# Expert outputs added by an accumulating scatter onto layer 1's x in DRAM, in place of choice rows that VectorE weighs and sums

## The chip, the cores and the metric

The kernel is written for one core of one Trainium2 chip. The metric is the device time of one execution in microseconds, the median over repeated runs; lower is better. A profiled execution gives a trace of every engine: TensorE (PE, with PEld for its weight loads), VectorE (DVE), ScalarE (ACT), GpSimd (POOL) and SyncE (SP), whose DMA queue is called SPq.

## What is computed

Four layers are applied one after another to x, 4 x 256 tokens of 256 channels. Each is `x = x + ffn(cond(x, ...))`. Only layer 1 matters here: a mixture of eight experts, each token sent to two of them. `C` below is `Ce`, an expert's output for a hidden state that has only its bias.

```python
def _L1_ffn_ref(x, rw1, rw2, w1, b1, w2, b2):
    logits = _gelu(x @ rw1) @ rw2
    probs = jax.nn.softmax(logits, axis=-1)
    wgt, idx = jax.lax.top_k(probs, TOP_K)
    E = w1.shape[0]
    out = jnp.zeros_like(x)
    for e in range(E):
        Ye = _gelu(x @ w1[e] + b1[e]) @ w2[e] + b2[e]
        Ce = _gelu(b1[e]) @ w2[e] + b2[e]
        for k in range(TOP_K):
            mask = idx[..., k] == e
            active = jnp.any(mask).astype(x.dtype)
            term = jnp.where(mask[..., None], Ye, Ce)
            out = out + active * wgt[..., k:k + 1] * term
    return out
...
x = x + _L0_ffn_ref(_L0_cond_ref(x, ...), ...)
x = x + _L1_ffn_ref(_L1_cond_ref(x, ...), ...)
x = x + _L2_ffn_ref(_L2_cond_ref(x, ...), ...)
x = x + _L3_ffn_ref(_L3_cond_ref(x, ...), ...)
```

The input of the experts is not x but `cond(x)`, so x of layer 1 itself is only added to.

## The kernel before

Tokens lie in 8 tiles of 128 (`x[:, i]`), which most of the program takes as four pairs, p = 0 to 3. Each engine has its own program, written out by hand in the order in which it runs; semaphores order the engines against each other. There is no planner.

**Layer 1.** The 2048 choices (two for each token) are sorted into 23 tiles of 128 slots (`TILES`), each tile of one expert; slots that stay empty are padding. VectorE makes the tables: `rowi` (L1200), the token row that a slot reads, and `rowo` (L1216), the row that it writes. For this, sixteen 128x46 matmuls (L1798) multiply `in_slot` with `holds`. `top` holds the two probabilities of each token (L1220). For each tile j, TensorE does `up_tile(j)` (L1787), `x_transpose(j + 1)` (L1817) and `down_tile(j - 1)` (L1827); ScalarE does the GELU (L648), copies the input and the expert's weights (L632, `copy_w1`), and copies the output of the tile into one of two buffers `yo` (L657, `store_yo`). GpSimd gathers the next inputs out of `token_rows` (L425) and scatters each output (L440) into `choice_rows`, a DRAM tensor with a row for every choice: the first choices of all tokens, then the second. A scatter is issued when its `yo` is ready and the scatter before it has landed; `store_yo(j)` waits for the scatter of tile j - 2. Expert weights are loaded by SP (L316, L318) into a ring of three; experts 0 to 2 are asked for as soon as x of layer 0 is complete.

Beside the tiles, VectorE sweeps the decay recurrences of the later layers (`late_ratio(n)`, n = 4 to 7, L959 to L978), which first write `scr` and then `ratio`.

**From layer 1 to layer 2.** When the last two scatters have landed, SP and ScalarE load the choice rows back (L332, L726), two loads of 256 KB for each pair, into `yr`, and SP loads the experts' bias outputs into `cb` (L326), which the first slot of each expert had scattered there. TensorE multiplies gates with `cb` (`bias(p)`, L1876), two matmuls for each pair. VectorE then does `combine(p)`:

```python
ve.tensor_tensor(pair(x, p), pair(x, p), ps[bias_banks[p]][:], ALU.add)
for i in (2 * p, 2 * p + 1):
    link(ve.scalar_tensor_tensor(x[:, i], yr[0][:, i], top[:, 0, i:i + 1], x[:, i], ALU.mult, ALU.add))
    ve.scalar_tensor_tensor(x[:, i], yr[1][:, i], top[:, 1, i:i + 1], x[:, i], ALU.mult, ALU.add)
```

`x_to_channels(p)` (L1886) transposes the summed x, ScalarE takes its sigmoid (L730), VectorE multiplies it (`scale_y2`, L1300) and splits it (`rest_y2`, L1307), and layer 2 starts: `gate_up_l2` (L1899), silu (L751), the gate product (`gate_l2`, L1315), `down_l2` (L1909), the sum onto x (`add_l2`, L1321). `keep_clock(bank, n)` (L1632) issues n matmuls whose results are not used.

**Layer 3's bias rows.** GpSimd splits them into bf16 parts (`bias_term(0)` to `(4)`) between the last five scatters; VectorE permutes them into `b1t` (L1280) just ahead of `combine(0)`. They are needed by the first matmuls of layer 3.

## Time and profile before

| | us |
|---|---|
| median of 3 runs | 409.18 |
| lowest, highest | 408.15, 409.41 |
| the profiled execution | 409.45 |
| its span in the trace | 407.7 |

The profiled execution is 0.27 us above the median; 1.75 us of it lie around the span. Its engines were busy for 373.4 (PE), 337.3 (DVE), 287.7 (ACT) and 90.2 us (POOL). The granted clock of TensorE was 0.982 of full speed over the span.

A timeline row reads: start, duration, engine, line, operation, output<-input, shapes, and in brackets the engine's idle time before it and what ended that. Times in rows are from the start of the span. Rows of the chain of waits read: start, duration, what. One fp32 matmul of the program stands as two records in the trace.

### The profile page before, as it was taken

The numbers are of one execution on the slowest core, as the hardware profiler recorded it, in microseconds if no ns is written. First come the engines' busy times: TensorE is split into PE (matmuls) and PEld (weight loads), VectorE is DVE, ScalarE is ACT, GpSimd is POOL, SyncE is SP. The second block draws the span as 40 slices with busy tenths as digits, with TensorE's granted clock in tenths as the row PEclk, the third lists the DMA queues.
The fourth block names the chain that finished last, engine by engine and source line by source line (L and its number), as shares of the span: only waits on it lengthen the run. The fifth ranks groups of instructions, "written<-read, shape, count | busy, mean of one in ns | idle before, by whom it ended". The sixth has DMA issues, their size and how long they took to land.

```text
span 407.7 us, 7150 instructions
## 1 busy us (share of the span) xinstructions
PE 373.4 (92%) x2549; PEld 316.7 (78%) x2549; DVE 337.3 (83%) x495; ACT 287.7 (71%) x513; POOL 90.2 (22%) x107
## 2 busy tenths in 40 slices
PE   3899895979889999999999999999998989999885
PEld 1898471758767899999999999999985888878453
DVE  4999978899867999999999970998405787999986
ACT  5999997897967398677575766767443554869873
POOL 4000210000030225352534512436530000000000
PEclk9999998899996999999999999999999999999999
DMA  7800000000077676211350488480005100000002
GB/s 264 279 2 2 1 0 2 0 2 0 2 240 278 237 241 205 82 41 40 104 181 27 154 261 322 119 270 26 27 27 174 47 2 0 2 0 2 0 29 77
DMA packets 22642, 38.41 MB, mean 94 GB/s; under 512 B 2072, under 2 KB 17064, under 8 KB 22480
## 3 DMA queue, kind: packets, MB, share of 16 engines
q1 hardware_dynamic: 17120, 24.98, 18.1%
q0 software_dynamic: 2480, 6.95, 5.2%
q10 hardware_dynamic: 3008, 6.03, 4.2%
q8 instruction: 21, 0.34, 0.3%
q14 instruction: 13, 0.11, 0.1%
HBM read 32.83 MB, written 5.11 MB: 93 GB/s over the span
## 4 chain that ended last, share of the span: by engine, by line
PE 67%; DVE 13%; ACT 13%; issue 4%; DMA 2%; SPq 0%; ACTq 0%; DVEq 0%
PE bank L1787 20%; PE bank L1827 20%; PE bank L1620 8%; PE bank L1909 3%; PE bank L1658 2%; PE bank L1899 2%; DVE big L1315 1%; PE bank L1676 1%; PE bank L1817 1%; DMA v<-in_kT 1%; DVE scr L905 1%; ACT big L497 1%; ACT big L492 1%; DMA g<-choice_rows 1%; ACT big L765 1%
## 5 line engine op out<-in xcount | busy, mean ns | idle before, releaser
L1827 PE MATMUL bank<-big,yT 128*128 (+1 forms) x368 | 83.6, 380 | 0.0
L648 ACT ACTIVATE yT<-bank,big 128x128 f32<-128x128 f32 x176 | 50.0, 368 | 41.9 <-PE bank L1787 39.4
L1827 PEld LDWEIGHTS bank<-big,yT 128*128 128x128 f32 x368 | 68.0, 190 | 8.7 <-issue 0.4
L392 POOL TENSOR_TENSOR small<-small 128x2 f32<-128x2 f32 (+1 forms) x9 | 9.6, 1071 | 164.2 <-DVE small L1350 71.0
L440 POOL DMA_INDIRECT choice_rows<-yo,rowo x23 | 31.0, 1350 | 59.3 <-ACT yo L657 42.9
L425 POOL DMA_INDIRECT xg<-token_rows,rowi x22 | 30.7, 1395 | 49.4 <-PE bank L1817 28.0
L1632 PE MATMUL bank<-zeros,identb 128*128 128x512 bf16 x103 | 27.5, 415 | 6.9 <-POOL identb L388 6.1
L1787 PE MATMUL bank<-ygT,w3T 128*128 128x128 f32 x256 | 30.2, 276 | 0.6 <-ACT ygT L638 0.6
L1787 PEld LDWEIGHTS bank<-ygT,w3T 128*128 128x128 f32 x256 | 29.8, 192 | 1.1 <-issue 0.7
L1787 PEld LDWEIGHTS bank<-ygT,big 128*128 128x128 f32 x256 | 29.8, 192 | 0.7 <-issue 0.4
L1787 PE MATMUL bank<-ygT,big 128*128 128x128 f32 x256 | 30.1, 275 | 0.0
L1899 PE MATMUL bank<-y2r,qgu 128*128 128x256 f32 x192 | 25.8, 290 | 1.4 <-ACT big L751 0.7
L975 DVE RECIPROCAL scr<-scr 128x1024 f32<-128x1024 f32 x4 | 26.2, 6553 | 0.1
L1787 PEld LDWEIGHTS bank<-ygT,y 128*128 128x128 f32 x224 | 26.0, 192 | 0.3
L1899 PEld LDWEIGHTS bank<-y2r,qgu 128*128 128x128 f32 x192 | 24.0, 191 | 2.9 <-ACT big L751 1.1
L1787 PE MATMUL bank<-ygT,y 128*128 128x128 f32 x224 | 26.1, 275 | 0.0
L1632 PEld LDWEIGHTS bank<-zeros,identb 128*128 128x128 bf16 x103 | 10.2, 105 | 19.2 <-POOL identb L388 6.1
L1658 PE MATMUL bank<-big 128*128 128x512 bf16 x64 | 17.3, 409 | 7.6 <-DVE big L1046 7.5
L1909 PE MATMUL bank<-scr,big 128*128 128x256 f32 x96 | 22.5, 384 | 1.6 <-DVE big L1315 1.6
L1909 PEld LDWEIGHTS bank<-scr,big 128*128 128x128 f32 x96 | 17.6, 190 | 4.3 <-issue 1.2
L1620 PE MATMUL bank<-identt,scr 128*128 128x128 f32 x144 | 18.0, 281 | 0.9 <-DVE scr L919 0.8
L1620 PEld LDWEIGHTS bank<-identt,scr 128*128 128x128 f32 x144 | 17.2, 197 | 1.6 <-DVE scr L919 1.3
(383 smaller groups left out, 821.8 us busy)
## 6 DMA issues: line engine op xcount, KB each, us to landing
big<-in_moe_w SPq DMA_DIRECT2D x16, 1024.0 KB, 6.9
v<-in_kT SPq DMA_DIRECT2D x2, 512.0 KB, 4.9
big<-in_gateT SPq DMA_DIRECT2D x1, 1024.0 KB, 7.3
big<-in_upT SPq DMA_DIRECT2D x1, 1024.0 KB, 9.3
big<-in_downT SPq DMA_DIRECT2D x1, 1024.0 KB, 11.0
x<-in_x_bsc SPq DMA_DIRECT2D x1, 1024.0 KB, 13.5
token_rows<-y POOLq DMA_DIRECT2D x4, 256.0 KB, 7.9
ek<-in_w3a ACTq DMA_DIRECT2D x1, 1024.0 KB, 7.7
```

The source lines that it names most:

```text
L392: gp.tensor_tensor(dst, src, pexp[:, 0:dst.shape[1]], ALU.pow).then_inc(dst_sem, 1)
L425: gp.indirect_dma_start(out=xg[:, j % 3], out_offset=None, in_=Y1, in_offset=bass.IndirectOffsetOnAxis(ap=rowi[:, j:j + 1], axis=0)).then_ ...
L440: gp.indirect_dma_start(out=YT, out_offset=bass.IndirectOffsetOnAxis(ap=rowo[:, j - 5:j - 4], axis=0), in_=yo[:, (j - 5) % 2], in_offset=N ...
L648: ins = sc.activation(hT[j % 2][:, c], ps[1 + 2 * (j % 2) + c // 4][:, (c % 4) * P:(c % 4 + 1) * P], ACT.Gelu, bias=b1s[:, c, j:j + 1] if ...
L975: link(ve.reciprocal(df, df))
L1620: ins = te.matmul(ps[bank + at // 4][:, (at % 4) * P:(at % 4 + 1) * P], src[:, tile_cols(i)], identf[:] if of_den else identt[:, i * P // ...
L1632: te.matmul(ps[bank][:], identb[:], zeros[:].bitcast(BF16), start=True, stop=True)
L1658: ins = te.matmul(ps[6 + m - 2 * (n % 2)][:], q0T[:, k, tile_cols(i)], wgu_t[:, m, k, h * 512:(h + 1) * 512], start=(k == 0), stop=(k == K ...
L1787: ins = te.matmul(ps[1 + 2 * (j % 2) + c // 4][:, (c % 4) * P:(c % 4 + 1) * P], w1c[j % 3][:, k * HI + c * P:k * HI + (c + 1) * P], ygT[:, ...
L1827: ins = te.matmul(ps[5 + 2 * (j % 2)][:, 0:C], hT[j % 2][:, c], big[:, bass.ds(at + (W2_AT + c * C), C)] if j else big[:, W2_AT + c * C:W2 ...
L1899: ins = te.matmul(bank_of((p, c, m))[:, j * 256:(j + 1) * 256], qgu[:, m, k, (2 * c + j) * P:(2 * c + j + 1) * P], y2r[:, p % 2, part, k], ...
L1909: ins = te.matmul(ps[3][:, t * C:(t + 1) * C], h2T[p % 2][:, c, t * P:(t + 1) * P], qd[:, c], start=(c == 0), stop=(c == HC2 - 1))
```

## The change

- SP stores x of layer 1 into a DRAM tensor `sum_rows` (`XT`) as soon as each pair of it is complete, 256 KB for each pair, ahead of the loads of the experts' weights, and zeroes the eight rows of the bias outputs there.
- The gate of every slot is worked out in the tiles' own layout: the two probabilities are split into three bf16 parts, multiplied into `in_tile` (`weighs`), and sixteen 128x69 matmuls with `in_slot` carry them into the slots (between tiles 1 and 2 on TensorE). VectorE sums them into `slot_gate` in the middle of `late_ratio(4)`.
- `store_yo` scales each output by its gate on the way, and the scatter adds it to the row of its token. Padding goes to 128 spare rows, one for each slot number. Both choices of a token have the same row.
- After the last scatter, SP loads the four pairs of sums straight into x (256 KB each), ScalarE loads `cb`. `combine(p)` is one addition.
- Eight of the ten matmuls of `keep_clock` among `bias` and `x_to_channels(0)` go; the last two come behind `bias(3)`.
- GpSimd's five `bias_term` steps come behind the landing of the last scatter; VectorE's copy into `b1t` comes behind `rest_y2(2)`.

```diff
             sp.wait_ge(s["zeroed"], 1)
             sp.dma_start(Y1[0:1, :], zeros[0:1, :]).then_inc(s["zero_row"], 16)
+            sp.dma_start(XT[1 + NT:1 + NT + E, :], zeros[0:E, :]).then_inc(s["zero_row"], 16)
+            sp.wait_ge(s["zero_row"], 32)
+            for p in range(G):
+                sp.wait_ge(s["x_l0"], 2 * p + 2)
+                sp.dma_start(XT[1 + 2 * p * P:1 + (2 * p + 2) * P, :].rearrange("(t p) c -> p t c", p=P),
+                             x[:, 2 * p:2 * p + 2]).then_inc(s["zero_row"], 16)
...
-            sp.dma_start(cb[0:E - 1, :], YT[1 + 2 * NT:2 * NT + E, :]).then_inc(s["ld_cb"], 16)
-            sp.wait_ge(s["ratio_ready"], 4)
-            sp.wait_ge(s["ps1_ready"], 2 * TILES)
-            for p in range(1, G):
-                for k in range(2):
-                    at = 1 + k * NT + 2 * p * P
-                    sp.dma_start(yr[k][:, 2 * p:2 * p + 2], YT[at:at + 2 * P, :].rearrange("(t p) c -> p t c", p=P)).then_inc(ld_yr[p], 16)
+            for p in range(G):
+                sp.dma_start(x[:, 2 * p:2 * p + 2],
+                             XT[1 + 2 * p * P:1 + (2 * p + 2) * P, :].rearrange("(t p) c -> p t c", p=P)).then_inc(ld_x1[p], 16)
...
-                    gp.indirect_dma_start(out=YT, out_offset=bass.IndirectOffsetOnAxis(ap=rowo[:, j - 5:j - 4], axis=0),
-                                          in_=yo[:, (j - 5) % 2], in_offset=None).then_inc(yg_stored[(j - 5) % 2], 16)
+                    gp.indirect_dma_start(out=XT, out_offset=bass.IndirectOffsetOnAxis(ap=rowo[:, j - 5:j - 4], axis=0),
+                                          in_=yo[:, (j - 5) % 2], in_offset=None, compute_op=ALU.add).then_inc(yg_stored[(j - 5) % 2], 16)
+            for b in range(2):
+                pool.wait_ge(yg_stored[b], 16 * ((TILES + 1 - b) // 2))
+            for n in range(5):
+                bias_term(n)
...
-                sc.activation(yo[:, j % 2], ps[5 + 2 * (j % 2)][:, 0:C], ACT.Copy).then_inc(s["yo_ready"], 1)
+                if j == 0:
+                    act.wait_ge(s["slot_gate_ready"], 1)
+                sc.activation(yo[:, j % 2], ps[5 + 2 * (j % 2)][:, 0:C], ACT.Copy, scale=slot_gate[:, j:j + 1]).then_inc(s["yo_ready"], 1)
...
-            for k in range(2):
-                act.dma_start(yr[k][:, 0:2], YT[1 + k * NT:1 + k * NT + 2 * P, :].rearrange("(t p) c -> p t c", p=P)).then_inc(ld_yr[0], 16)
+            act.dma_start(cb[0:E - 1, :], XT[1 + NT:NT + E, :]).then_inc(s["ld_cb"], 16)
...
+            for m in range(3):
+                ins = ve.tensor_tensor(weighs[:, :, m], in_tile, top_part[:, m].unsqueeze(2).to_broadcast([P, 2 * T, TILES]), ALU.mult)
+            ins.then_inc(s["weighs_ready"], 1)
...
             def combine(p):
                 dve.wait_ge(s["bias_ready"], p + 1)
-                ve.tensor_tensor(pair(x, p), pair(x, p), ps[bias_banks[p]][:], ALU.add).then_inc(s["bias_added"], 1)
-                for i in (2 * p, 2 * p + 1):
...
+                dve.wait_ge(ld_x1[p], 16)
+                ve.tensor_tensor(pair(x, p), pair(x, p), ps[bias_banks[p]][:], ALU.add).then_inc(s["l1_done"], 2)
...
+                if j == 2:
+                    pe.wait_ge(s["slot_gate_ready"], 1)
                 if j >= 2:
                     down_tile(j - 1, before)
+                if j == 1:
+                    pe.wait_ge(s["weighs_ready"], 1)
+                    for n in range(2 * T):
+                        ins = te.matmul(ps[7][:, 0:3 * TILES], in_slot[:, n], weighs[:, n].rearrange("p m j -> p (m j)"),
+                                        start=(n == 0), stop=(n == 2 * T - 1))
+                    ins.then_inc(s["slot_gate_ps"], 1)
...
             bias(0)
-            keep_clock(6, 4)
             bias(1)
-            keep_clock(6, 4)
             x_to_channels(0)
-            keep_clock(6, 2)
             bias(2)
             bias(3)
+            keep_clock(6, 2)
```

On TensorE, between the last tile and layer 2 (`cb` rows are `bias`, `x` rows `x_to_channels(0)`, `zeros` rows `keep_clock`), stands before:

```order
L1632 MATMUL bank<-zeros,identb 128x512 [waits act_copies,dve_copies]
L1632 MATMUL bank<-zeros,identb 128x512 x6
L1876 MATMUL bank<-cb,big 128x256 [waits gcT_ready,ld_cb,ld_b2]
L1876 MATMUL bank<-cb,big 128x256
L1632 MATMUL bank<-zeros,identb 128x512 x4
L1876 MATMUL bank<-cb,big 128x256 x2
L1632 MATMUL bank<-zeros,identb 128x512 x4
L1886 MATMUL bank<-identf,x 128x128 [waits l1_done]
L1886 MATMUL bank<-identf,x 128x128 x3
L1632 MATMUL bank<-zeros,identb 128x512 x2
L1876 MATMUL bank<-cb,big 128x256 x4
```

and now:

```order
L1650 MATMUL bank<-zeros,identb 128x512 [waits act_copies,dve_copies]
L1650 MATMUL bank<-zeros,identb 128x512 x6
L1902 MATMUL bank<-cb,big 128x256 [waits gcT_ready,ld_cb,ld_b2]
L1902 MATMUL bank<-cb,big 128x256 x3
L1912 MATMUL bank<-identf,x 128x128 [waits l1_done]
L1912 MATMUL bank<-identf,x 128x128 x3
L1902 MATMUL bank<-cb,big 128x256 x4
L1650 MATMUL bank<-zeros,identb 128x512 x2
L1925 MATMUL bank<-y2r,qgu 128x256 [waits y2h_ready,l2_int]
```

All four bias pairs and the transposes now follow each other without clock matmuls between.

On VectorE, from the copy into `b1t` through the first `combine`, stands before:

```order
L1280 COPY big<-scr 128x1024 [waits br_ready]
L1288 TENSOR_TENSOR x<-x,bank 128x512 [waits bias_ready,ld_sgu]
L1294 SCALAR_TENSOR_TENSOR x<-y,small,x 128x256 [waits bias_added,ld_yr_0]
L1295 SCALAR_TENSOR_TENSOR x<-g,small,x 128x256 [waits dve_step]
L1294 SCALAR_TENSOR_TENSOR x<-y,small,x 128x256 [waits bias_added,ld_yr_0]
L1295 SCALAR_TENSOR_TENSOR x<-g,small,x 128x256 [waits dve_step]
L1300 TENSOR_TENSOR yT<-yT,ratio 128x2x256 [waits sig2]
L1307 TENSOR_TENSOR y2r<-yT,y2r 128x512 [waits y2h_ready]
L1288 TENSOR_TENSOR x<-x,bank 128x512 [waits bias_ready]
L1294 SCALAR_TENSOR_TENSOR x<-y,small,x 128x256 [waits bias_added,ld_yr_1]
```

The `x<-y` and `x<-g` rows are the multiply-adds. Around the same copy, further down, stands now:

```order
L1328 TENSOR_TENSOR big<-bank,big 128x512 [waits gu2_ready,silu2_ready]
L1313 TENSOR_TENSOR yT<-yT,ratio 128x2x256 [waits sig2]
L1308 TENSOR_TENSOR x<-x,bank 128x512 [waits ld_x1_3,bias_ready]
L1320 TENSOR_TENSOR y2r<-yT,y2r 128x512 [waits y2h_ready]
L1313 TENSOR_TENSOR yT<-yT,ratio 128x2x256 [waits sig2]
L1334 TENSOR_TENSOR x<-x,bank 128x512 [waits l1_done,down2]
L1320 TENSOR_TENSOR y2r<-yT,y2r 128x512 [waits gu2_ready,y2h_ready]
L1508 COPY big<-scr 128x1024 [waits br_ready]
L1350 TENSOR_TENSOR big<-big,g 128x512 [waits act_copies,dve_copies,sig3]
```

The copy, once ahead of `combine(0)`, stands between the last `rest_y2` of this part and `norm_in(0)` of layer 3 (`big<-big,g`), and `combine` is one row (`x<-x,bank ... ld_x1`).

On VectorE, from the end of the gate table (`top`) into `late_ratio(4)`, stands now:

```order
L1246 CAST top_part<-small 128x16
L1247 TENSOR_TENSOR top_rest<-small,top_part 128x16 [waits dve_step]
L1248 CAST top_part<-top_rest 128x16 [waits dve_step]
L1249 TENSOR_TENSOR top_rest<-top_rest,top_part 128x16 [waits dve_step]
L1250 CAST top_part<-top_rest 128x16 [waits dve_step]
L1252 TENSOR_TENSOR ratio<-ratio,top_part 128x16x23 [waits dve_step]
L1252 TENSOR_TENSOR ratio<-ratio,top_part 128x16x23 x2
L963 TENSOR_SCALAR scr<-scr,ew 128x1025
L964 SCALAR_TENSOR_TENSOR scr<-scr,ek 128x1024 [waits dve_step]
L965 SCALAR_TENSOR_TENSOR scr<-ek,scr 128x1024
L968 TENSOR_REDUCE row_c<-bank 128x23 [waits slot_gate_ps]
L969 TENSOR_TENSOR slot_gate<-slot_gate,row_c 128x23 [waits dve_step]
```

The first seven rows are new. So are the last two, which wait for TensorE's sixteen matmuls; the scan that writes `ratio` comes behind them. The three between are the start of `late_ratio(4)`.

## Rows read from the trace of the kernel before

**Rows 1.** The page, chain that ended last, by engine

```profile
PE 67%; DVE 13%; ACT 13%; issue 4%; DMA 2%; SPq 0%; ACTq 0%; DVEq 0%
```

**Rows 2.** The chain of waits in the tiles: first and last TensorE pieces

```profile
144.54 2.02 PE bank L1787 x16
...
301.90 3.65 PE bank L1827 x16
```

**Rows 3.** The timeline behind the last tile

```profile
306.73 0.96 POOL L440 DMA_INDIRECT choice_rows<-yo,rowo  x1 [3.20 <-ACT yo L657]
...
309.87 0.34 SPq L326 DMA_DIRECT2D cb<-choice_rows  x1
...
311.65 1.13 PE L1876 MATMUL bank<-cb,big 16*128 16x256 f32 x4
...
312.88 0.69 DVE L1288 TENSOR_TENSOR x<-x,bank 128x512 f32<-128x512 f32 x1 [2.68 <-PE bank L1876]
...
316.23 0.66 PE L1886 MATMUL bank<-identf,x 128*128 128x128 f32 x4 [0.46 <-DVE x L1295]
...
317.25 1.99 PE L1876 MATMUL bank<-cb,big 16*128 16x256 f32 x8
...
319.17 6.12 PE L1899 MATMUL bank<-y2r,qgu 128*128 128x256 f32 x48
```

**Rows 4.** The timeline, TensorE's slot matmuls

```profile
135.89 0.56 PE L1798 MATMUL bank<-yT,ratio 128*128 128x46 bf16 x16
```

**Rows 5.** The timeline, VectorE ahead of and in late_ratio(4), ScalarE's first copy

```profile
132.63 0.55 DVE L1185 TENSOR_TENSOR yT<-yT,iota_i 128x368 bf16<-128x368 bf16 x1
...
142.54 0.23 DVE L1230 TENSOR_TENSOR small<-small 128x64 f32<-128x64 f32 x1
...
145.76 2.26 DVE L961 TENSOR_TENSOR_SCAN scr<-ek,scr 128x1024 f32<-128x1024 f32 x1
...
151.66 0.37 ACT L657 ACTIVATE yo<-bank 128x256 f32<-128x256 f32 x1
```

**Rows 6.** Waits: engine line waited for, us in total, times, longest

```profile
DVE w3T L1274 <- PE bank L284: 15.4, 1, 15.4
```

**Rows 7.** Windows (us, busy by engine, clock, DMA share, GB/s); ScalarE's copy for expert 2

```profile
127.00:130.00 3.00, 3.00 (x9) 1.02 (x8) 2.34 (x8) 2.97 (x3) 0.00 (x0) 0.50 1.02 397
142.00:144.00 2.00, 2.00 (x12) 1.75 (x11) 1.87 (x5) 1.89 (x2) 0.49 (x1) 1.00 0.23 68
...
144.49 1.91 ACT L632 ACTIVATE y<-big 128x2048 f32 x1
```

**Rows 8.** DMAs, us to landing: last scatter; a gather at 189; y load; all scatters

```profile
choice_rows<-yo,rowo POOLq DMA_INDIRECT x1, 3.1
...
xg<-token_rows,rowi POOLq DMA_INDIRECT x1, 3.5
...
y<-choice_rows ACTq DMA_DIRECT2D x1, 256.0 KB, 2.6
...
DMA to landing us min/median/max: 2.4/3.6/7.7
```

**Rows 9.** The timeline, third gate product of layer 2 and its neighbours

```profile
324.37 0.84 ACT L751 ACTIVATE big<-bank,small 128x256 f32<-128x256 f32 x2 [1.08 <-PE bank L1899]
...
325.79 0.68 DVE L1315 TENSOR_TENSOR big<-bank,big 128x512 f32<-128x512 f32 x1
...
326.53 2.86 PE L1909 MATMUL bank<-scr,big 128*128 128x256 f32 x12 [0.80 <-DVE big L1315]
```

**Rows 10.** The timeline, the copy into b1t, and the norm that it now precedes

```profile
309.13 1.07 DVE L1280 COPY big<-scr 128x1024 bf16<-128x1024 bf16 x1
...
333.84 0.69 DVE L1337 TENSOR_TENSOR big<-big,g 128x512 bf16<-128x512 f32 x1
...
335.99 0.69 DVE L1315 TENSOR_TENSOR big<-bank,big 128x512 f32<-128x512 f32 x1 [0.19 <-ACT big L751]
```

**Rows 11.** A window in which TensorE did nothing

```profile
65.80:69.00 3.20, 0.00 (x0) 0.00 (x0) 3.08 (x6) 3.11 (x7) 0.41 (x1) 0.94 0.00 0
```

59 lines of the change are left out of this document (33 added, 26 removed).

## Prediction

> **What bounds the kernel now.** I read the chain of waits first, for which engine carries the end: TensorE has 67% of it [rows 1], and from 144.54 us to 305.5 us the chain is nothing but TensorE, 22 of the 23 tiles of layer 1 at (301.90 + 3.65 - 144.54) / 22 = 7.3 us each, of which the first and the last link stand there, with some 50 like them between [rows 2]. In that stretch a microsecond on another engine is free and a microsecond on TensorE is a microsecond of the kernel. Then I read the timeline behind the last tile, where the chain leaves TensorE: last scatter at 306.73, its landing seen by SP and ScalarE at 309.87 (call this moment L), bias matmuls, VectorE's sums, and the transposes of x at 316.23, or L + 6.36, the first matmul of layer 2 at 319.17 [rows 3]. I compare the placing of every moved instruction with these two stretches.
>
> **1. The sixteen gate matmuls.** They sit on TensorE between tile 1 and tile 2, in the full stretch. Sixteen matmuls of the same kind with 46 columns instead of 69 took 0.56 us [rows 4]; 69 columns could at most cost in proportion, 0.84. I take 0.56, since the rows start evenly and faster than one 128-column fp32 matmul would let them: **+0.56 us**. Do they wait? Their operands are made on VectorE, whose last small step of the gates is now at 142.54. In front of it come 5 more small instructions in the row table, of which most need not wait for each other (I put 0.65 us), behind it 5 linked ones at 0.23 or a little less (1.1) and 3 products at 0.55 (1.65) [rows 5], together 3.4 us: ready near 146.2, and wanted at 148.6, two halves of 2.02 us behind 144.54 [rows 2]. They are in time. The gate itself is summed after the second sweep, which ends at 148.02 + 3.4 = 151.4 [rows 5], plus two small instructions: 151.9. ScalarE wants it for its first copy, now at 151.66 [rows 5], and TensorE ahead of the down matmuls of tile 1. Those come behind the whole up part of tile 2 (four pieces of 2 us behind 144.54, about 152.6, and 0.56 more with the new matmuls). ScalarE loses 0.2 us, TensorE nothing. VectorE is 3.9 us later for the rest of the tiles, and sits idle for 15.4 us ahead of the copies of w3T [rows 6], so that cover holds four times over.
>
> **2. The stores of x, 1 MB on SP.** Three of the four are issued while SP waits for x anyway; the last one stands in front of the loads of the first experts. One issue (0.4 us) and 256 KB at the 397 GB/s of the busy stretch at 127 to 130 (0.7 us) put those loads 1.1 us later. Expert 2 is the tight one: its transfers end before 144 us (DMA share 0.23 in 142 to 144) and ScalarE copies it at 144.49 [rows 7]. Even if they end at 143.3 they are in time; bound 0 to +1.1, I take 0.
>
> **3. The last scatter adds.** No row shows an accumulating DMA. It has to read the destination as well. From below: the plain scatter lands in 3.1 us, so 0 more (less is excluded, since it does all that the plain one does). From above: a whole gather of the same rows behind it, 3.5 us more [rows 8]. In the same quiet tile a gather landed in 3.5 and a scatter in 2.4, the quickest of all, so reading DRAM instead of the core's memory is worth about 1.1 us; an accumulating scatter does both reads side by side. I take **+1.0**, nearest to that pair. Of this 0.2 is hidden, since the first sum waits for the bias matmul at L + 3.0 while the load takes 2.6 [rows 3, 8]: **+0.8**. What the Trainium skill says on it (Collectives: The Full Stack, section "The bandwidth ceiling: the fold count and why AG ≠ RS ≠ AR"): an add in the DMA engines is paid not in the adding but in two source reads per chunk, which halve the rate. By that rule at its strongest, with all of the scatter's time being transfer, the term would be +3.1 before hiding and the whole sum about zero or just above it.
>
> **4. From L to the transposes.** Now the bias matmul pair 0 starts at 311.65, behind the seven clock matmuls, and its four records take 1.13; the sum of the pair follows at 312.88, and then four fused multiply-adds, on the last of which TensorE waits [rows 3]. In the changed kernel the first load brings sums, so one addition of 0.69 is left. It starts at L + 3.0 and ends at L + 3.7. TensorE meanwhile does pairs 0 and 1 from L + 1.8 to L + 3.8 (1.99 us for eight such records [rows 3]). So the transposes start at L + 3.8 instead of L + 6.36: **-2.55**. From the transposes to the first gate matmul of layer 2 it is 2.94 us now, TensorE and the sigmoid chain ending together [rows 3]; the same four bias matmuls and two clock matmuls are still in between, so it stays 2.94.
>
> **5. VectorE in the first part of layer 2.** Sixteen multiply-adds go, but nearly all lay beside TensorE's work. One place counts: the third gate product started at 325.79, held up by multiply-adds, while ScalarE's silu was ready at 325.21; TensorE waited for it until 326.53 [rows 9]. **-0.50**.
>
> **6. The copy of b1t.** It cost 1.07 us at 309.13, where VectorE waited for L. It goes directly ahead of the norm, which starts at 333.84, and the first gate product of the next pair follows at 335.99 with a slack of 0.2 [rows 10]. That copy has no cover there: I take 1.07 less twice the slack of 0.2, since both the norm and the gate product have some: **+0.65**, bound 0 (all hidden) to +1.07. GpSimd's bias terms, seven short operations of its own, now start at L; the copy wants them 24 us later, so I cost them at nothing.
>
> **Sum**: 0.56 + 0 + 0.8 - 2.55 - 0.50 + 0.65 = **-1.04 us**. Against the profiled execution that is 409.45 - 1.04 = 408.4; that execution stands 0.27 above the median of its runs, 409.18, so the median should be **408.1 us**. A change under 0.3%, 1.2 us, cannot be told from none here.
>
> **Rivals.**
> *A. The accumulate costs nothing extra, or the copy is hidden.* With term 3 at 0 the sum is -1.84; with term 6 at 0 as well it is -2.5: 407.3 to 406.7. For it: a scatter is mostly fixed latency. Against it: gathers land later than scatters.
> *B. The landing doubles and the clock holds.* Term 3 becomes 3.1 - 0.2 = 2.9, the sum +1.06, 410.2. This is the case by the page's rule. For it: the add needs both reads and the queue is one. Against it: 128 KB at the 397 GB/s of [rows 7] are 0.3 us of its 3.1.
> *C, the slower side. A late landing starves TensorE and its clock falls.* TensorE has its seven clock matmuls until 311.7 and then nothing until the bias rows have been loaded. The eight clock matmuls around the bias pairs are gone. In the trace of before the engine did nothing from 65.80 to 69.00, and the mean granted clock of that stretch was 0.94, so it fell at its end from 1.00 (2.4 GHz) [rows 11]; at 127 to 130 it ran at 0.50 (1.2 GHz) for three microseconds of full work [rows 7]. With a landing 2.5 us late or more, TensorE stands still for about as long as then. Three microseconds at half speed cost about 3 us beside B's +1.06: about 413.2. It decides only from that 2.5 us on.
> *D. The tiles stall.* Each scatter waits for the one before it, and ScalarE's copy of a tile waits for the scatter two tiles back. Plain ones landed in up to 7.7 us [rows 8], with 7.3 us to a tile. If accumulating ones took 14 us there, the buffer would come free late in some of the tiles: +1 to +5 us, 410 to 414. Against it: the median landing is 3.6.
>
> **Chances.** My forecast with term 3 between 0.4 and 1.6: 50%, of which about a third goes past -1.2. A 20%, B 12% (near half of it past +1.2 with a longer landing), C 9%, D 9%. So faster by over 0.3%: 0.17 + 0.20 = 0.37; within: 0.33 + 0.07 = 0.40; slower: 0.05 + 0.09 + 0.09 = 0.23. The range goes from A's end, 406.6, through B with its highest bound, 411.0; C and the worse half of D lie outside.
>
> **What would show it.** Right: 16 more matmuls of about 0.56 us ahead of tile 2 and no gap before its down matmuls; scatters landing in about 4 us in quiet stretches; the transposes at L + 3.8; the third gate product without a wait for VectorE; the b1t copy between the last sum and the norm, and the norm about 0.9 us late against TensorE. Wrong: a clock below 1.0 between 306 and 325; transposes later than L + 4.5; tile periods over 7.25 us; a last scatter that lands in over 5.5 us; expert 2's copy waiting for its load.

## The result: 412.65 us, slower, outside the range

The changed kernel takes 412.65 us (median of 22 executions, 409.20 to 414.68), the kernel before 408.76 in the same comparison (22 executions, 407.24 to 410.56). The ratio is 1.0083, with a 95% interval of 1.0065 to 1.0101: 3.4 us slower, 2.7 to 4.1 (3.9 by the medians). Here and below a ratio leaves out executions over 1.5% above a kernel's fastest. The prediction said 408.1, with a range from 406.6 to 411.0. The profiled execution took 413.72 us, its span is 411.9, against 409.45 and 407.7 before.

### The profile after

The new lines answer to the old ones so: scatter L440, x loads L337, bias products L1902, transposes L1912, first products of layer 2 L1925 (gate and up) and L1935 (down), sum L1308, scale_y2 L1313, rest_y2 L1320, gate product L1328, b1t copy L1508, norm L1350, GpSimd's bias terms L413 to L425. First the chain of waits (start, us, what): the first gather, the gate matmuls and the last piece of the last tile, for [rows 2]. Counts of matmuls (x8) are counts of records: a matmul of `bias(p)` stands as two, a transpose and a gate or down product as one.

```profile
137.42 5.21 DMA xg<-token_rows,rowi
...
148.20 0.54 PE bank L1879 x16
...
302.07 3.65 PE bank L1845 x16
```

The gate matmuls cost 0.54 us, and the last tile ends 0.17 later than before. Next, the timeline behind it, for [rows 3]: GpSimd, then SP, then TensorE, then VectorE.

```profile
302.80 1.55 POOL L440 DMA_INDIRECT sum_rows<-yo,rowo  x1 [5.48 <-ACT yo L663]
307.93 1.55 POOL L440 DMA_INDIRECT sum_rows<-yo,rowo  x1 [3.58 <-DMA sum_rows<-yo,rowo]
...
313.94 2.60 POOL L425 TENSOR_TENSOR scr<-scr 64x1280 f32<-64x1280 f32 x1
316.61 1.24 POOL L422 CAST scr<-scr 64x1280 bf16<-64x1280 f32 x1
317.94 2.95 POOL L425 TENSOR_TENSOR scr<-scr 32x1280 f32<-32x1280 f32 x1
...
311.54 2.06 SPq L337 DMA_DIRECT2D x<-sum_rows  x4
...
310.43 1.46 PE L1650 MATMUL bank<-zeros,identb 128*128 128x512 bf16 x6 [1.07 <-ACT g L726]
313.33 1.96 PE L1902 MATMUL bank<-cb,big 16*128 16x256 f32 x8 [1.44 <-issue]
315.37 0.66 PE L1912 MATMUL bank<-identf,x 128*128 128x128 f32 x4
315.96 2.48 PE L1902 MATMUL bank<-cb,big 16*128 16x256 f32 x8
...
319.21 1.19 PE L1925 MATMUL bank<-y2r,qgu 128*128 128x256 f32 x4
321.49 8.18 PE L1925 MATMUL bank<-y2r,qgu 128*128 128x256 f32 x44 [1.08 <-DVE y2r L1320]
...
330.52 2.86 PE L1935 MATMUL bank<-scr,big 128*128 128x256 f32 x12 [0.41 <-DVE big L1328]
...
314.63 0.69 DVE L1308 TENSOR_TENSOR x<-x,bank 128x512 f32<-128x512 f32 x1 [5.25 <-PE bank L1902]
316.76 1.65 DVE L1313 TENSOR_TENSOR yT<-yT,ratio 128x512 f32<-128x512 f32 x1 [1.44 <-ACT yT L734]
319.10 2.33 DVE L1320 TENSOR_TENSOR y2r<-yT,y2r 128x512 fp32r<-128x512 f32 x1 [0.69 <-ACT y2r L741]
...
337.65 1.11 DVE L1508 COPY big<-scr 128x1024 bf16<-128x1024 bf16 x1
338.68 0.68 DVE L1350 TENSOR_TENSOR big<-big,g 128x512 bf16<-128x512 f32 x1
```

Three things stand there that the prediction did not have. The last scatter is held by the landing of the one before it and starts at 307.93, 5.86 us behind the start of the last tile's last piece, where it was 4.83 [rows 2, 3]. VectorE's two steps on the way to the first gate product take 1.65 and 2.33 us, each beside an operation of GpSimd, where both took 0.69 before. And the last 44 records of the first gate and up products take 8.18 us, where all 48 took 6.12 [rows 3]. The windows (length, TensorE's busy time, granted clock, DMA share, GB/s) tell why:

```profile
312.00:313.00 1.00, 0.00 (x0) 1.00 0.19 24
...
316.00:317.00 1.00, 1.00 (x6) 1.00 0.23 81
317.00:318.00 1.00, 1.00 (x5) 0.66 0.00 0
318.00:319.00 1.00, 1.00 (x4) 0.50 0.00 0
```

The granted clock falls from 1.00 (2.4 GHz) to 0.50 (1.2 GHz) between 317 and 318 us and is back at 1.00 only from 328. Before the fall TensorE stood still for 1.07 and 1.44 us, and then did little but the 16 records of the bias products. The mean clock of a whole execution is 0.969 to 0.982 in all 22 executions; in h1, an experiment below whose profile holds the clock, it is 0.981 to 0.990. The DMA view gives the landings: the scatter ahead of the last, the last, and the packets of GpSimd's queue (2480 before).

```profile
sum_rows<-yo,rowo POOLq DMA_INDIRECT x1, 4.9
...
sum_rows<-yo,rowo POOLq DMA_INDIRECT x1, 3.6
...
q0 software_dynamic: 4688, 6.95, 8.9%
```

Where the 4.2 us of span came from, cut at the same events in the profiles (h1 and i2 are experiments below):

| stretch, us | before | after | h1 | i2 |
|---|---|---|---|---|
| start to last piece of the last tile | 301.90 | 302.07 | 301.39 | 302.06 |
| from there to the loads of sums (L) | 7.97 | 9.47 | 9.63 | 7.34 |
| L to the transposes | 6.36 | 3.83 | 4.27 | 4.18 |
| transposes to first gate product | 2.94 | 3.84 | 3.18 | 3.18 |
| first gate product to first down product | 7.36 | 11.31 | 7.44 | 7.44 |
| span | 407.7 | 411.9 | 406.8 | 405.0 |

Of the +4.2, the landing is +1.50, the ready-made sums -2.53, the slowed VectorE and TensorE +0.90 and +3.95, with 0.17 ahead of it all and 0.2 behind it.

### The profile page after: what moved, and what is told of

Its sections match the earlier page's. It is cut to its first block, busy times and chain, and to the rows that moved or that the text cites. A ratio compares the mean times of both kernels' runs of the same rounds, so it can differ in the third digit from the quotient of the medians.

```text
span 411.9 us, 7152 instructions
## 1 busy us (share of the span) xinstructions
PE 371.9 (90%) x2545; PEld 315.6 (77%) x2557; DVE 331.6 (80%) x494; ACT 290.0 (70%) x513; POOL 101.5 (25%) x107
## 3 DMA queue, kind: packets, MB, share of 16 engines
q0 software_dynamic: 4688, 6.95, 8.9%
## 4 chain that ended last, share of the span: by engine, by line
PE 58%; DVE 24%; ACT 9%; issue 6%; DMA 2%; SPq 0%; DVEq 0%; ACTq 0%; POOLq 0%
PE bank L1805 19%; PE bank L1845 19%; PE bank L1935 3%; PE bank L1638 3%; DVE scr L909 2%; PE bank L1925 2%; PE bank L1676 2%; DVE scr L912 2%; DMA xg<-token_rows,rowi 1%; PE bank L1835 1%; DVE big L1328 1%; PE bank L1650 1%; DMA v<-in_kT 1%; PE bank L1798 1%; ACT big L769 1%
## 5 line engine op out<-in xcount | busy, mean ns | idle before, releaser
L440 POOL DMA_INDIRECT sum_rows<-yo,rowo x23 | 43.3, 1883 | 81.3 <-ACT yo L663 50.5
L431 POOL DMA_INDIRECT xg<-token_rows,rowi x22 | 29.8, 1353 | 38.5 <-DVE rowi L1208 20.8
L1650 PE MATMUL bank<-zeros,identb 128*128 128x512 bf16 x90 | 24.7, 424 | 9.0 <-POOL identb L394 6.1
L1925 PE MATMUL bank<-y2r,qgu 128*128 128x256 f32 x192 | 29.3, 312 | 2.6 <-DVE y2r L1320 1.1
L1925 PEld LDWEIGHTS bank<-y2r,qgu 128*128 128x128 f32 x192 | 27.0, 214 | 4.8 <-DVE y2r L1320 1.4
L1676 PE MATMUL bank<-big 128*128 128x512 bf16 x60 | 16.3, 404 | 8.6 <-DVE big L1054 8.1
L1935 PE MATMUL bank<-scr,big 128*128 128x256 f32 x96 | 22.5, 384 | 1.2 <-DVE big L1328 1.2
L1935 PEld LDWEIGHTS bank<-scr,big 128*128 128x128 f32 x96 | 17.6, 190 | 4.1 <-issue 1.4
L663 ACT ACTIVATE yo<-bank,slot_gate 128x256 f32<-128x256 f32 x23 | 10.9, 474 | 10.9 <-PE bank L1845 10.7
```

What stands on the lines that cost most here:

```text
L431: gp.indirect_dma_start(out=xg[:, j % 3], out_offset=None, in_=Y1, in_offset=bass.IndirectOffsetOnAxis(ap=rowi[:, j:j + 1], axis=0)).then_ ...
L440: gp.indirect_dma_start(out=XT, out_offset=bass.IndirectOffsetOnAxis(ap=rowo[:, j - 5:j - 4], axis=0), in_=yo[:, (j - 5) % 2], in_offset=N ...
L663: sc.activation(yo[:, j % 2], ps[5 + 2 * (j % 2)][:, 0:C], ACT.Copy, scale=slot_gate[:, j:j + 1]).then_inc(s["yo_ready"], 1)
L1650: te.matmul(ps[bank][:], identb[:], zeros[:].bitcast(BF16), start=True, stop=True)
L1676: ins = te.matmul(ps[6 + m - 2 * (n % 2)][:], q0T[:, k, tile_cols(i)], wgu_t[:, m, k, h * 512:(h + 1) * 512], start=(k == 0), stop=(k == K ...
L1925: ins = te.matmul(bank_of((p, c, m))[:, j * 256:(j + 1) * 256], qgu[:, m, k, (2 * c + j) * P:(2 * c + j + 1) * P], y2r[:, p % 2, part, k], ...
```

## The experiments

Each kernel was timed beside the kernel before on the same chip. Where the clock falls in many executions, the median says more than the ratio, so both stand here. One execution of each was profiled: in e1, g2, i1 and i2 it is among the two fastest, in e4 among the two slowest. One execution of g2 took 979 us, for no reason that I know, and does not count in its ratio.

| kernel | median us (lowest to highest), executions | ratio to before, 95% | clock in the profile, 310 to 330 us |
|---|---|---|---|
| after | 412.65 (409.20 to 414.68), 22 | 1.0083, 1.0065 to 1.0101 | 0.50 from 318 |
| e1 | 412.93 (409.92 to 416.63), 6 | 1.0119, 1.0074 to 1.0163 | falls at 316 |
| e2 | 415.86 (413.14 to 418.65), 6 | 1.0179, 1.0139 to 1.0219 | falls behind 324 |
| e3 | 416.79 (409.26 to 418.30), 12 | 1.0066, 1.0031 to 1.0100 | falls at 314 |
| e4 | 414.50 (409.62 to 419.39), 12 | 1.0094, 1.0062 to 1.0127 | falls at 318 |
| f1 | 413.53 (412.08 to 415.53), 6 | 1.0112, 1.0075 to 1.0149 | falls at 320 |
| f2 | 412.60 (408.83 to 414.70), 12 | 1.0070, 1.0039 to 1.0101 | falls at 318 |
| f3 | 413.29 (410.81 to 416.24), 6 | 1.0103, 1.0059 to 1.0147 | falls at 314 |
| f4 | 410.86 (409.61 to 412.70), 12 | 1.0047, 1.0024 to 1.0070 | falls at 318 |
| g1 | 410.93 (409.21 to 413.66), 11 | 1.0064, 1.0039 to 1.0090 | 1.00 |
| g2 | 410.31 (408.27 to 411.20), 12 | 1.0036, 1.0012 to 1.0060 | 1.00 |
| g3 | 410.46 (408.85 to 411.95), 9 | 1.0054, 1.0025 to 1.0083 | 1.00 |
| g4 | 418.74 (417.33 to 419.96), 6 | 1.0251, 1.0217 to 1.0284 | falls at 316 |
| h1 | 408.98 (407.53 to 409.69), 12 | 1.0003, 0.9985 to 1.0022 | 1.00 |
| h2 | 409.14 (407.58 to 409.44), 12 | 0.9998, 0.9981 to 1.0016 | 1.00 |
| h3 | 408.48 (407.37 to 412.67), 12 | 1.0009, 0.9983 to 1.0035 | 1.00 |
| h4 | 408.84 (407.49 to 410.05), 12 | 0.9997, 0.9976 to 1.0017 | 1.00 |
| i1 | 410.02 (408.73 to 416.81), 12 | 1.0023, 0.9995 to 1.0050 | 1.00 |
| i2 | 408.13 (406.28 to 409.77), 12 | 0.9981, 0.9957 to 1.0005 | 1.00 |

The theories at the start: **T1**, GpSimd's bias terms slow VectorE on the critical path; **T2**, the clock fell because the clock matmuls between the bias products are gone; **T3**, the adding scatter lands late, and its successor waits for it. (The name T5 stands for the b1t copy in e4 and for the refined theory of the clock in g1.)

### e1 to e4: putting pieces back

e1, the terms back between the last scatters:

```diff
@@ GpSimd, loop over tiles, ahead of a scatter
+                if j >= TILES:
+                    if j == TILES:
...
+                        bias_term(0)
+                    if j < TILES + 4:
+                        bias_term(j - TILES + 1)
@@ behind the loop
-            for n in range(5):
-                bias_term(n)
```

> The changed kernel with GpSimd's bias terms put back between the last scatters, where the kernel before has them (the b1t copy stays behind the layer's second rest_y2). Theory T1: GpSimd's terms behind the last scatter stretch VectorE's two critical operations there (scale_y2 1.65 us, rest_y2 2.33 us, each 0.69 before) and so starve TensorE. T1 expects scale_y2 and rest_y2 back near 0.7 us, the 2.6 us they took too long gone, and the time 2 to 2.6 us under the changed kernel's (about 410.3). Theory T2: what was lost comes from TensorE's clock (granted 0.50 from 318 to 327 us), which fell because the eight clock matmuls among the bias matmuls were taken out. T2 expects the clock still at 0.50 in the first gate and up products, these products still over 8 us, and the time within 1 us of the changed kernel's. Theory T3: the last accumulating scatter lands 1.7 us later, since it waits for the landing of the one before it, and that is all in the rest: untouched here, so the last loads of sums start at the same place.

The timeline of e1, VectorE, shows the mechanism undone, and its window (TensorE) the clock still falling:

```profile
315.32 0.69 DVE L1316 TENSOR_TENSOR yT<-yT,ratio 128x512 f32<-128x512 f32 x1 [1.44 <-ACT yT L737]
316.71 0.69 DVE L1323 TENSOR_TENSOR y2r<-yT,y2r 128x512 fp32r<-128x512 f32 x1 [0.69 <-ACT y2r L744]
...
314.00:320.00 6.00, 6.00 (x24) 0.64 0.13 46
```

scale_y2 and rest_y2 are back at 0.69 each, as T1 said, but the time is not 2 to 2.6 us lower: 412.93 against 412.65 by the medians (the profiled execution, 409.92, is the fastest of the six). The slowing is real, and taking it away alone gains nothing that can be told while the clock falls.

e2, the clock matmuls back; e3, both; e4, both and the b1t copy back ahead of the first sum:

```diff
             bias(0)
+            keep_clock(6, 4)
             bias(1)
+            keep_clock(6, 4)
             x_to_channels(0)
+            keep_clock(6, 2)
             bias(2)
             bias(3)
-            keep_clock(6, 2)
```

> The changed kernel with the ten clock matmuls back among the bias matmuls (4, 4 and 2, where the kernel before has them; the changed kernel has 2 behind). T2 (the clock fell for want of them) expects the granted clock at 0.8 or more in the first gate and up products, these 48 matmuls back near 6.1 us from 8.2, and a time 2 to 3 us under the changed kernel's (about 410). T1 (GpSimd's terms beside VectorE) expects scale_y2 and rest_y2 still at 1.65 and 2.33 us, a wait of TensorE for the second half of the operands still there, and at most 1 us gained.

> The changed kernel with both: the bias terms back between the last scatters and the ten clock matmuls back among the bias matmuls. If T1 and T2 each carry a part, the sum of both gains: about 4 us under the changed kernel, 408.5 to 409.5, level with the kernel before, with T3's later last scatter (+1.7) paid for by the sums that are loaded ready made (transposes 3.8 us behind the landing instead of 6.4). If one of them is enough to hold the clock, this is within 0.5 us of that one alone.

> As the one before, and the b1t copy (1.1 us on VectorE) back ahead of the first combine, where it ran while VectorE waited for the last scatter. In the changed kernel it stands between rest_y2 and the first normalisation and made that start 0.9 us late. Theory T5 (the copy is on the path) expects 0.5 to 1.0 us less than the kernel with two things back, so about 408.2 and faster than the kernel before by 0.5 us or so; its rival (the copy is hidden, since the next gate products wait for TensorE anyway) expects no difference over 0.3 us.

T2 as I put it fell: all three are slower by the median than the changed kernel. Their profiles show TensorE idle for 1.66, 2.03 and 2.46 us ahead of the bias products, and the clock at 0.50 afterwards. In e3 and e4 it falls among the bias products. In e2 it does not: it holds to 324, and falls only behind a second idle stretch, of 1.57 us, which the slowed VectorE opens ahead of the gate products (VectorE, TensorE, window):

```profile
319.10 2.38 DVE L1313 TENSOR_TENSOR yT<-yT,ratio 128x512 f32<-128x512 f32 x1 [3.27 <-ACT yT L734]
...
322.29 0.71 PE L1925 MATMUL bank<-y2r,qgu 128*128 128x256 f32 x4 [1.57 <-ACT y2r L741]
...
314.00:320.00 6.00, 6.00 (x28) 1.00 0.43 146
```

So T1's slowing can also cost the clock. And with the sums loaded ready made, eight clock matmuls ahead of the transposes are no filling but 2 us of path (from the first bias product to the transposes 3.93 us in e2, against 2.04 in the changed kernel). What the five profiles so far share is the idle stretch ahead of the bias products (1.44 us or more); in the kernel before the clock matmuls last until the bias products start. That gave the next theory.

### f1 to f4: the idle stretch

**T4**: the idle stretch that the late landing opens makes the clock fall. f1 changes one number (keep_clock(6, 7) to keep_clock(6, 16) ahead of the wait for the bias rows), f2 puts the terms back as well, f3 takes the seven away in the kernel before, f4 takes the adding away (its output lacks the sums of the residual and of the other choice, as those of h2 and i2 do):

```diff
@@ f3, the kernel before
             pe.wait_ge(s["act_copies"], 4)
-            keep_clock(6, 7)
@@ f4, the changed kernel
-  in_=yo[:, (j - 5) % 2], in_offset=None, compute_op=ALU.add)
+  in_=yo[:, (j - 5) % 2], in_offset=None)
```

> The changed kernel with one number changed: 16 clock matmuls instead of 7 ahead of the wait for the bias rows, so that TensorE works through the 1.44 us in which it waited for the late rows (9 more of 0.21 us at the full clock, 1.9 us). Theory T4: the clock falls because of this idle stretch, which the later landing of the last scatter opens (idle 0.05 us before the bias matmuls in the kernel before, 1.4 to 2.5 us in the changed kernel and its variants, in all of which the clock then fell to 0.50). T4 expects a granted clock of 1.00 from 310 to 330 us and 1.5 to 3 us under the changed kernel's median (410 to 411). Its rival, that the clock falls because the matmuls between the bias products are gone, or for a reason outside this stretch, expects the clock to fall as before and no gain.

> As f1, and GpSimd's bias terms back between the last scatters. T1 (the terms stretch scale_y2 and rest_y2 by 2.6 us) and T4 together: both operations at 0.7 us, the clock at 1.00, the first gate and up products at 6.1 us and without a wait inside; 407 to 408.5 us, level with the kernel before or up to 1 us under it. If T1 is nothing on the whole, it equals f1 within 0.5 us.

> The kernel before without the seven clock matmuls ahead of its bias products, nothing else: it opens there an idle stretch of TensorE of about 2.5 us (0.85 + 1.67) where the kernel before has 0.85. T4 expects that the clock falls here too, to 0.50 for 5 to 10 us between 312 and 330 us in at least some runs, and the time 2 to 5 us over the kernel before, with more spread between runs. The rival (the idle stretch does not matter) expects the clock at 1.00 and the time within 0.5 us of the kernel before.

> The changed kernel with plain scatters onto the same rows: the DMA writes the gated expert rows and does not add them, so the output lacks the sum of the residual and the other choice; everything else is as it was. Theory T3 (adding in the DMA makes a scatter's issue 1.55 us instead of 0.98 and its landing about 1.2 us later, and since each waits for the one before it, the last one lands 1.7 us later): issue back at 0.98 us, the last scatter issued when its rows are ready and not on the landing of the one before, loads of sums start about 1.5 us earlier against the last product of the tiles, idle of TensorE ahead of the bias products under 0.3 us, and then, by T4, the clock at 1.00; only T1's 2.6 us and the late b1t copy left, so 409 to 410 us. If accumulation is not what delays it, L stays and so do the idle stretch and the time.

f3 shows the cause on the kernel before, with nothing else of the change in it. Its timeline and windows, TensorE:

```profile
311.72 1.10 PE L1875 MATMUL bank<-cb,big 16*128 16x256 f32 x4 [2.62 <-DMA cb<-choice_rows]
...
314.00:316.00 2.00, 2.00 (x6) 0.56 1.06 349
316.00:318.00 2.00, 2.00 (x8) 0.50 0.65 227
```

An idle stretch of 2.62 us (0.85 before), and the clock falls within 3 us and stays at 0.50 to 326: 413.29 us, 4.2 more than the kernel before, as T4 expected. But T4 alone is not the whole: f1 and f2 have no idle right ahead of the bias products and the clock falls later, at 320 and 318. f2 is telling, since TensorE is busy there with no gap over 0.1 us from 310.41 on:

```profile
313.80 1.96 PE L1905 MATMUL bank<-cb,big 16*128 16x256 f32 x8
...
316.43 2.50 PE L1905 MATMUL bank<-cb,big 16*128 16x256 f32 x8
...
316.00:318.00 2.00, 2.00 (x11) 0.94 0.34 118
318.00:320.00 2.00, 2.00 (x7) 0.50 0.00 0
```

Sixteen records of bias products with 16 rows each, with four transposes between them, precede the fall. In the kernel before clock matmuls stand between the same products, and the clock holds. f4 (no adding): the last scatter starts on its rows again (`<-ACT yo`), the idle ahead of the bias products is gone, and the clock still falls at 318; 410.86 us, 1.8 under the changed kernel.

```profile
306.87 0.97 POOL L440 DMA_INDIRECT sum_rows<-yo,rowo  x1 [3.21 <-ACT yo L663]
```

### g1 to g4: dense work, and GpSimd alone

g1 joins f2 and e2. g2 places the clock matmuls beside the path and has the b1t copy back ahead of the first sum; g3 is g2 with the late copy. In all three GpSimd's terms are back between the last scatters:

```diff
@@ g2, behind the gates' last transposes
+            pe.wait_ge(s["dve_copies"], 2)
+            keep_clock(0, 5)
...
-            keep_clock(6, 7)
+            keep_clock(6, 16)
@@ g2, the bias products
             bias(0)
-            bias(1)
+            keep_clock(6, 5)
             x_to_channels(0)
+            keep_clock(6, 2)
+            bias(1)
+            keep_clock(6, 2)
             bias(2)
-            bias(3)
             keep_clock(6, 2)
@@ ahead of the first down product
                     x_to_channels(1)
+                    bias(3)
```

> The changed kernel with the bias terms back between the last scatters, 16 clock matmuls ahead of the bias products (7 in the changed kernel), and the ten between and behind them as the kernel before has them. Theory T5: the clock holds only if TensorE is without an idle stretch ahead of the bias products and works on clock matmuls between them as well; either alone was not enough (fill alone fell at 318 and 320 us, those between alone at 320). T5 expects 1.00 in every stretch from 310 to 330 us and first gate and up products of 6.1 us. The matmuls ahead of the transposes cost about 2 us of path, so the time is 408.5 to 410. Rival: what falls is not set by TensorE's work in this stretch; then 0.50 appears again within 310 to 330 us and the time is 412 or more.

> As g1, but with the clock matmuls where they should stand beside the path: 5 in place of the second bias product ahead of the first transposes (that slot waits for VectorE's sum), 2 between the others, the fourth bias product moved ahead of the layer's first down product, 5 more clock matmuls right behind the last transposes of the gates, and the b1t copy back ahead of the first sum. T5 expects the clock at 1.00 to 330 us, transposes 3.8 us behind the landing, 3.5 us from there to the first gate product: 406.5 to 408.5, as fast as the kernel before or up to 2 us faster. The rival expects the clock to fall as before and 411 or more.

> As g2, with the b1t copy (1.1 us) left where the changed kernel has it, ahead of the layer's first normalisation. If the copy is on the path, 0.5 to 1.1 us more than g2; if it is hidden, within 0.3 us of g2.

All three hold 1.00 in every window from 310 to 330 us, and the first products take their old time; in g1's timeline:

```profile
321.59 6.12 PE L1928 MATMUL bank<-y2r,qgu 128*128 128x256 f32 x48
```

With the terms back, the clock held only where both halves were filled: with the first alone it fell at 318 (f2), with the second alone at 314 (e3). Whether it would hold so with the terms late no run shows; e2 speaks against it. The times fell less than I expected (410.93 and 410.31, not 408.5 to 410 and 406.5 to 408.5), because my filling was itself on the path. The copy: g3 is 0.15 us over g2 by the medians, less than either interval; in the profiles the norm starts 18.70 us behind the transposes in g2 and 19.54 in g3, and the spans from the transposes on are 92.3 and 92.8 us. So it delays the norm by 0.84 and the end by some 0.5, which the timing can't tell from nothing.

g4 moves both the terms and the copy in the kernel before, as the change does (the first diff, reversed, and the copy's three lines).

> The kernel before with GpSimd's bias terms behind the last scatter and the b1t copy ahead of the first normalisation, as the change has them; sums, scatters and clock matmuls as before. T1 (the terms slow VectorE): scale_y2 and rest_y2 well over 0.69 us each, and the 16 multiply-adds of the combination beside the terms slower too, first gate and up products late by 2 to 3 us, the clock perhaps falling behind that: 411 to 413 us. Rival (the terms are hidden and the stretch in the changed kernel had another cause): within 1.2 us of the kernel before, the copy alone.

It took 418.74 us, 2.5% more. Its timeline, GpSimd, VectorE, TensorE:

```profile
314.27 2.67 POOL L419 TENSOR_TENSOR scr<-scr 32x1280 f32<-32x1280 f32 x1
317.00 1.33 POOL L413 CAST scr<-scr 32x1280 bf16<-32x1280 f32 x1
...
314.39 2.82 DVE L1287 SCALAR_TENSOR_TENSOR x<-y,small,x 128x256 f32<-128x256 f32 x1
317.25 1.35 DVE L1288 SCALAR_TENSOR_TENSOR x<-g,small,x 128x256 f32<-128x256 f32 x1
...
318.66 1.12 PE L1883 MATMUL bank<-identf,x 128*128 128x128 f32 x4 [4.90 <-DVE x L1288]
```

The multiply-add that starts 0.12 us behind a GpSimd operation ends 0.27 us after it (317.21 against 316.94); the next one likewise (318.60 against 318.33). Each took 0.48 us before. TensorE waits 4.90 us and its clock falls: T1's mechanism and the clock's fall together, and up to 0.5 us for the copy, over twice what I expected. In the changed kernel the same is to be read: scale_y2 ends 0.56 us behind the cast (317.85), rest_y2 0.54 behind the subtraction (320.89), while the sum L1308 of one such operand and one from a PSUM bank takes 0.69 beside the subtraction of 313.94. The Trainium skill has the rule (SBUF — State Buffer, section "Who interferes with whom"): a VectorE instruction with two inputs in SBUF needs the port that GpSimd reads through, and whichever came first holds it for its whole length. The rows agree in both points.

### h1 to h4, i1 and i2: what is left

h1 leaves 2 of g2's 6 clock matmuls between the transposes and the first gate product. h2 is h1 with plain scatters, h3 issues the stores of x behind the load of the third expert, h4 is the kernel before with keep_clock(0, 5) added behind the gates' last transposes.

> As g2, with only 2 clock matmuls (not 6) in the slot between the first transposes and the first gate product: there the operand of VectorE and ScalarE is ready 2.7 us behind the transposes, and TensorE's queue in g2 held the product back to 3.87 us. Theory: 1 us of what g2 still loses is my own filling; expected is a first gate product 2.8 to 3.1 us behind the transposes, the clock at 1.00, and 0.7 to 1.1 us less than g2 (409.3 or so by the median, level with the kernel before plus 0.5). If the clock falls again for want of these four, 411 or more.

> As h1 with plain scatters onto the same rows: the output lacks the sums of the residual and of the other choice, all else is as it was. It prices the adding DMA with the clock held. T3: last scatter issued on its rows at once, landing 1.2 us sooner, loads of sums 1.5 to 2 us earlier against the last product of the tiles; the time 1.3 to 1.8 us under h1 (407.7), so that the change with the clock held and without the price of adding would be a gain of 0.5 to 1 us over the kernel before. If h2 equals h1 within 0.4 us, the landing is not what is left.

> As h1, with the stores of x into the rows of sums issued behind the third expert's load instead of one by one while the residual is made. Theory: the stores compete with the stores of the token rows and the first loads of experts, and the first gather (landing 5.2 us in the changed kernel's profile, on the chain there) and the head lose up to 1 us: then 0.5 to 1 us less than h1. Rival (costless, as my prediction had it): within 0.4 us of h1, or slower by what the fourth expert's load loses.

> Control: the kernel before with 5 more clock matmuls behind the gates' last transposes, which fill the 0.85 us of idle there. The clock is at 1.00 in that stretch already, so no gain is expected: within 0.4 us of the kernel before. A gain of 1 us or more would mean that the kernel before, too, loses its clock here in some executions, and that g2 has to be compared with this kernel and not with the one before.

h1 is level with the kernel before (1.0003), 1.3 us under g2 by the medians and by the ratios: my own filling had cost that. h4 shows no change, so the kernel before does not lose its clock there. h3's median is 0.5 us under h1's and its ratio 0.0006 over it, with intervals that overlap: where the stores of x stand makes no difference that can be told. h2 did not answer: the loads of sums start earlier (309.30 against 311.02), yet both kernels run 21 clock matmuls first, which last until 313.7 in h2, long after the rows are there.

```profile
309.10 4.70 PE L1653 MATMUL bank<-zeros,identb 128*128 128x512 bf16 x21
313.73 1.13 PE L1907 MATMUL bank<-cb,big 16*128 16x256 f32 x4
```

i1 therefore has 15 of them, and the terms on VectorE, in its idle time ahead of the w3T copies; i2 has 10 and plain scatters.

```diff
@@ VectorE, ahead of the w3T copies
+            link(ve.memset(pick[:], 0.0))
...
+            link(ve.tensor_copy(br, brf))
+            link(ve.tensor_tensor(brf[64:P], brf[64:P], br[64:P], ALU.subtract))
+            link(ve.tensor_copy(br[64:P], brf[64:P]))
+            link(ve.tensor_tensor(brf[96:P], brf[96:P], br[96:P], ALU.subtract))
+            ve.tensor_copy(br[96:P], brf[96:P]).then_inc(s["br_ready"], 1)
```

> As h1, with the bias terms on VectorE in its idle 18 us ahead of the w3T copies (GpSimd has none left), and 15 clock matmuls ahead of the bias products instead of 21, since the 21 ended 0.3 us later than the bias rows were there. In h1 the terms (1.25 to 5 us in each of four rounds) stand in the chain of the last scatters, each of which starts only when the one before has landed. Theory T3b: that chain, not the rows of the last tile, sets the landing: without the terms the last scatter starts up to 1.5 us sooner, bias products and all behind 0.6 to 1.5 us sooner, the clock at 1.00; 407.5 to 408.4 us, faster than the kernel before by 0.2 to 1.4 us. Rival: the scatter ahead of the last takes 5 us to land when it starts on time (302.80 to 307.9 in the changed kernel, whose last scatters have no terms between them), so that nothing is gained; then it is h1 again within 0.3 us, or slower if TensorE's idle before the bias products costs the clock.

> As i1 with plain scatters (the output lacks the sums of the residual and of the other choice) and 10 clock matmuls ahead of the bias products, so that neither filling nor terms hide the landing: the price of adding in the DMA, with the clock held. By the profiles of the changed kernel and of f4 the loads of sums start 1.5 to 2 us sooner against the last product of the tiles; expected is 1.2 to 2 us less than i1 if it waits for the landing all along. If the clock falls for want of the five matmuls, 410 or more, and the price stays unsettled.

i1, GpSimd, SP and TensorE, then SP and TensorE of i2:

```profile
302.57 1.55 POOL L424 DMA_INDIRECT sum_rows<-yo,rowo  x1 [5.48 <-ACT yo L643]
307.77 1.55 POOL L424 DMA_INDIRECT sum_rows<-yo,rowo  x1 [3.65 <-DMA sum_rows<-yo,rowo]
...
311.60 2.07 SPq L337 DMA_DIRECT2D x<-sum_rows  x4
...
313.44 1.10 PE L1893 MATMUL bank<-cb,big 16*128 16x256 f32 x4 [1.05 <-issue]
```

```profile
309.40 1.91 SPq L337 DMA_DIRECT2D x<-sum_rows  x4
...
313.58 0.60 PE L1903 MATMUL bank<-identf,x 128*128 128x128 f32 x4
```

The rival won in i1: with no terms among the last scatters the one ahead of the last starts on time, takes 5.2 us until its successor may start, and L does not move. TensorE was idle again for 1.05 us, and 3 of 12 executions took 414.3 to 416.8 us, at a mean clock of 0.975 or less where the others have 0.981 to 0.987: in these I take the clock to have fallen, though no profile shows it. i2 against i1 is the price of adding: L comes 2.4 us sooner behind the last tile's last piece (7.34 against 9.75 us), the medians are 408.13 and 410.02, the ratios 0.9981 and 1.0023 (1.7 us). Even i2's interval, up to 1.0005, holds no gain over the kernel before that is clear of noise. No version that computes the whole result beat the kernel before.

## Why the prediction was wrong

Three steps failed. GpSimd's terms were costed at nothing. The clock matmuls that the change removes were priced only in rival C, at 9%, and not in the sum. And term 3 took the last scatter to start when it did before. Step by step:

**1, the gate matmuls: right.** 0.54 us against 0.56, without a wait, and no gap ahead of the down matmuls of tile 1. Rival D did not come either: scatters took up to 8.8 us to land, yet the 22 tiles took 157.7 us, gate matmuls included, against 157.4.

**2, the stores of x at nothing: right as far as it can be told** (h3). The first gather, not looked at, took 5.2 us to land and TensorE waited 0.51 us for it; the same wait is 0.16 us in e1 and absent in h1, so it is not owed to the change as a whole.

**3, the landing: the step failed by a missing wait.** +0.8 was the last scatter's own longer landing, less 0.2 that was to be hidden. It landed in 3.6 us instead of 3.1, and nothing of that was hidden. The price of adding was about right there: plain scatters onto the same rows land in 2.4 us (f4, i2), so adding costs 1.2 where I took 1.0. That a plain scatter lands 0.7 us sooner on these rows than on the choice rows I had not seen, and no run shows why. But each scatter waits for the one before, and the one before took 4.9 us to land (3.1 before), so the last started 1.03 us later against the last tile (5.86 us behind its last piece instead of 4.83). My own +1.0 put into this wait would have made it only 0.15 us (an estimate: 302.55 + 4.1, and the 0.23 us from that landing to the next start, against 306.73); the rest is that this one scatter landed 1.8 us later. The landing came 1.50 us later than before, and 2.4 later than with plain scatters onto the same rows (i1, i2). The Trainium skill (Collectives: The Full Stack, "The bandwidth ceiling: the fold count and why AG ≠ RS ≠ AR") says that an add needs two source reads and that this halves the rate. The landing did not double: 3.6 against 2.4 us for the last scatter, 4.1 against 3.2 in the median of the 23 (changed kernel, f4). The packets of the queue went from 2480 to 4688; no row shows the two reads by themselves.

**4, the sums ready made: right from L on, wrong behind it.** The transposes came at L + 3.83, as forecast (3.8). "It stays 2.94" from there to the first gate product failed: it was 3.84, since VectorE's product took 1.65 us, and TensorE's own matmuls in between, which ran into the fallen clock, ended no sooner.

**5, the third gate product: right in kind.** TensorE's wait ahead of the first down product is 0.41 us instead of 0.80, a gain of 0.4 of the 0.5.

**6, the copy: right in kind, its neighbour wrong.** The copy stands where it was put and delays the norm by 0.84 us (g3 against g2), the end by about 0.5. The error is the sentence behind it, "I cost them at nothing", on GpSimd's terms. I asked only when their result was wanted, not which engine they stand beside, and they lie right beside VectorE's two steps of the critical path: 2.6 us more there. The "seven short operations" ran from 311.57 to 322.55, single ones for up to 2.95 us. In the kernel before, moving them and the copy costs 10 us, the clock's fall included (g4).

**Rival C happened, and earlier than I said.** I gave the clock 9%, from a landing 2.5 us late on. It fell with one 1.5 us late, and also without any idle ahead of the bias products, where these ran one behind another (f1, f2, f4). I had named the removed clock matmuls in C without a price or a condition of their own. That C's time, 413.2, is near the measured 412.65 is luck: it has the landing at +2.9, where it came 1.5 us late, and nothing for GpSimd's terms. The clock is the larger part: it is behind most of the 3.95 us between the gate and down products, and holding the clock with clock matmuls placed anew and undoing the two moves takes the median from 412.65 to 408.98 (h1). How much of that is T1's by itself stays open: by e1 nothing, by f2 against f1 0.9 us, both within their spread.

## What to carry to other kernels

Filler matmuls are part of a schedule: when a change moves a transfer beside them, count again the stretch that they cover, and look at the granted clock of the stretch behind it, not only at idle time. Here neither the stretch ahead of the small products nor the places between them were enough when filled alone (f2, e3). Then place them beside the path; in front of a step that became ready sooner they are the path. Where work is moved to GpSimd's free time, ask what VectorE does at that moment and from where its inputs come. In a chain of transfers that wait for each other, a longer landing counts once for the last and once more for each that no longer ends before the next one's data is ready.
